# Two depthwise convolutions over eight cores: transfers and normalisations moved forward in the job order

## The edit

The loads of x halves 3, 4 and 5, of the first two 11x11 blocks and the steps that lay out the 11x11 taps stand at earlier jobs. The normalisation of first group 2 stands at job 8 where it stood at job 12, its statistics and one of group 3's are placed anew. The first normalisation's gathering and its writing of scale and bias are divided between ScalarE and VectorE; 5 of 6 channels are gathered before the last channel's statistics. In the first two jobs the low part of x precedes the differences. In later jobs with a normalisation, its moments come behind other work of VectorE, and near the last first job a clear of a block moves on either side of other GpSimd work.

```diff
--- before.py
+++ after.py
@@ -62,7 +62,7 @@
 T_RING = 2
 Y_RING = 2
 AHEAD = 2
-NORM_STEPS = 13
+NORM_STEPS = 9
 SCALE_STEPS = 5
 
 
@@ -192,7 +192,7 @@
 
 
 
-NORM1_AT = {g: AT[(FIRST, g, 0)] - AHEAD - (1 if g == 1 else 2) for g in range(1, GROUPS)}
+NORM1_AT = {g: AT[(FIRST, g, 0)] - AHEAD - {1: 1, 2: 6, 3: 2}[g] for g in range(1, GROUPS)}
 NORM2_AT = {g: AT[(FIRST, g, CG - 1)] + (1 if g == 0 else 2) for g in range(GROUPS)}
 NORM_AT = {**{(FIRST, g): n for g, n in NORM1_AT.items()}, **{(SECOND, g): n for g, n in NORM2_AT.items()}}
 NORMS = [(FIRST, 0)] + sorted(NORM_AT, key=lambda x: NORM_AT[x])
@@ -203,7 +203,7 @@
 
 SPREAD = NORMS[1:]
 
-MEASURED_AHEAD = {1: (2, 2, 2, 1, 1, 1), 2: (4, 4, 3, 2, 1, 1), 3: (10, 8, 6, 4, 2, 1)}
+MEASURED_AHEAD = {1: (2, 2, 2, 1, 1, 1), 2: (4, 4, 3, 3, 2, 1), 3: (10, 6, 6, 4, 2, 1)}
 MEASURED_AT = {}
 for g, n in NORM1_AT.items():
     for c in range(CG):
@@ -213,7 +213,7 @@
 STORED_AT = {}
 for h in range(2, X_HALVES):
     STORED_AT.setdefault(AT[(SECOND, h // 2, CH * (h % 2) + CH - 1)] + 2, []).append(h)
-LOADED_AT = {1: [2], 2: [3], 7: [4], 9: [5]}
+LOADED_AT = {1: [2], 2: [3, 4], 3: [5]}
 LAST = GROUPS - 1
 assert X_RING == 2 * LAST
 CHANNEL_STORED_AT = {AT[(SECOND, 0, c)] + 2: c for c in range(CG)}
@@ -383,6 +383,8 @@
         parts1_ready = sem("parts1_ready")
         parts2_ready = sem("parts2_ready")
         norm_chain = sem("norm_chain")
+        first_gathered = sem("first_gathered")
+        first_written = sem("first_written")
         parts_gathered = sem("parts_gathered")
         moments_ready = sem("moments_ready")
         variance_raised = sem("variance_raised")
@@ -577,6 +579,13 @@
                     queue.dma_start(padded[c0:c1, at:at + each * f1.period],
                                     rows1[start + c0:start + c1, held].rearrange("p l n -> p (l n)")).then_inc(stored, 16)
 
+        def gathered_part(q, c0, c1):
+
+            count = min(2, HALVES - 2 * q)
+            at = sum(min(2, HALVES - 2 * p) for p in range(q)) * CG * 6
+            held = gathered[:, at:at + count * CG * 6].rearrange("p (k c n) -> p k c n", c=CG, n=6)
+            return held[:, :, c0:c1, :], part1[B * q:B * q + B, 0:count, c0:c1, :]
+
         block = ctx.enter_context(nc.Block())
 
         @block.sync
@@ -628,22 +637,20 @@
                                 load_second(sp, N_EARLY + b, BAND_ORDER)
                     elif next_in_block(k) is not None:
                         load_second(sp, next_in_block(k), BAND_ORDER)
-                if n == 4:
+                if n == 1:
+                    sp.wait_ge(padded1_stored, 16 * 9)
+                for h in LOADED_AT.get(n, []):
+                    if h == X_RING - 2:
+                        sp.wait_ge(padded2_stored, 16 * 2)
+                        sp.wait_ge(toep2_zeroed, 1)
+                        for k in range(T_RING):
+                            load_second(sp, k, BAND_ORDER)
+                    load_x(h)
+                if n == 1:
                     sp.wait_ge(w2_lo_ready, 2)
                     for e, size in enumerate((f2.plane, size2)):
                         sp.dma_start(padded2[:, e * f2.plane:e * f2.plane + size], padded2_tile[QUARTER * e:QUARTER * e + C, 0:size]
                                      ).then_inc(padded2_stored, 16)
-                if n == 5:
-                    sp.wait_ge(padded2_stored, 16 * 2)
-                    sp.wait_ge(toep2_zeroed, 1)
-
-                    load_second(sp, 0, BAND_ORDER)
-                if n == 6:
-                    load_second(sp, 1, BAND_ORDER)
-                if n == 1:
-                    sp.wait_ge(padded1_stored, 16 * 9)
-                for h in LOADED_AT.get(n, []):
-                    load_x(h)
                 if n in CHANNEL_LOADED_AT:
                     c = CHANNEL_LOADED_AT[n]
                     h, at = 2 * LAST + c // CH, c % CH
@@ -742,18 +749,21 @@
                                         ).then_inc(residual_added, 1)
 
             for n in range(len(JOBS)):
+                def clear(b):
+                    pool.wait_ge(conv_done, FIRST_JOBS[-2] + 1)
+                    nc.gpsimd.memset(toep1[:, 0, b * f2.block:(b + 1) * f2.block].bitcast(F32), 0.0).then_inc(idle_cleared, 1)
+
+                if n == LAST_FIRST:
+                    clear(0)
                 for k in transposed_during(n):
                     differences(k)
-                if n == LAST_FIRST:
-
-                    pool.wait_ge(conv_done, FIRST_JOBS[-2] + 1)
-                    for b in range(LATE_BLOCKS):
-                        nc.gpsimd.memset(toep1[:, 0, b * f2.block:(b + 1) * f2.block].bitcast(F32), 0.0).then_inc(idle_cleared, 1)
+                if n == 0:
+                    nc.gpsimd.memset(toep2[:].bitcast(F32), 0.0).then_inc(toep2_zeroed, 1)
+                    pool.wait_ge(toep2_zeroed, 1)
                 if not adds_on_vector(n):
                     add_residual(n)
-                if n == 1:
-                    nc.gpsimd.memset(toep2[:].bitcast(F32), 0.0).then_inc(toep2_zeroed, 1)
-                    pool.wait_ge(toep2_zeroed, 1)
+                if n == LAST_FIRST:
+                    clear(1)
 
         @block.scalar
         def _(act):
@@ -765,7 +775,8 @@
                 if c == 0 and (conv, g) in SPREAD:
                     act.wait_ge(norm_written, (SPREAD.index((conv, g)) + 1) * BANDS)
                 elif c == 0:
-                    act.wait_ge(norm_chain, (NORMS.index((conv, g)) + 1) * NORM_STEPS)
+                    act.wait_ge(norm_chain, NORM_STEPS)
+                    act.wait_ge(first_written, 2)
                 if n > 0:
 
                     act.wait_ge(xt_ready, n)
@@ -913,7 +924,16 @@
             idle_rows = slice(B * (BANDS - 1), P)
             zeros = bass.AP(xt, B * (BANDS - 1) * N_T * B + AT_EVEN * B, [[N_T * B, B], [0, 8 * BANK]])
             nc.scalar.activation(acc[idle_rows].rearrange("p k n -> p (k n)"), zeros, ACT.Copy).then_inc(acc_zeroed, 1)
+            act.wait_ge(parts1_ready, 2 * (CG - 1))
+            for q in range(BANDS):
+                nc.scalar.activation(*gathered_part(q, 0, CG - 1), ACT.Copy).then_inc(first_gathered, 1)
+            act.wait_ge(parts1_ready, 2 * CG)
+            for q in range(2):
+                nc.scalar.activation(*gathered_part(q, CG - 1, CG), ACT.Copy).then_inc(first_gathered, 1)
             root(0)
+            act.wait_ge(norm_chain, NORM_STEPS - 2)
+            for q in range(2, BANDS):
+                nc.scalar.activation(norm1[B * q:B * q + B, 0, :], small[:, 6:8], ACT.Copy, scale=small[:, 0:1]).then_inc(first_written, 1)
             for n in range(AHEAD):
                 normalise(n)
                 high_inner(n)
@@ -941,15 +961,18 @@
 
             for n in range(len(JOBS)):
                 spread = NORMS_AT[n]
-                if not copied_ahead(n):
+                if not copied_ahead(n) and n != LAST_FIRST + 2:
                     copy_middle(n)
                 if n + AHEAD in JUST_NORMED:
                     normalise(n + AHEAD)
                 for x in spread:
-                    if x[0] == FIRST:
+                    if x[0] == FIRST and waits_for_own(n):
                         gather(*x)
                 if n + AHEAD + 1 not in JUST_NORMED:
                     normalise(n + AHEAD + 1)
+                if n == 0:
+                    lay_taps2()
+                    high_taps2()
                 if copied_ahead(n + 1):
                     copy_middle(n + 1)
                 if waits_for_own(n):
@@ -964,8 +987,12 @@
                 else:
                     high_inner(n + AHEAD)
                     for x in spread:
+                        if x[0] == FIRST:
+                            gather(*x)
                         deviation(*x)
                     high_outer(n + AHEAD)
+                    if n == LAST_FIRST + 1:
+                        copy_middle(n + 1)
                     if n > 0 and is_first(n - 1):
                         statistics2(n - 1)
                 for x in spread:
@@ -973,19 +1000,13 @@
                 for x in NORMS_AT.get(n + 1, []):
                     if x[0] == SECOND and x[1] > 0:
                         gather(*x)
-                if n == 1:
-                    lay_taps2()
-                if n == 2:
-                    high_taps2()
 
         @block.vector
         def _(dve):
             done = [0]
 
-            def normalisation(conv, g):
-
-                f = NORMS.index((conv, g))
-                parts_ready, norm = (parts1_ready, norm1) if conv == FIRST else (parts2_ready, norm2)
+            def normalisation():
+
                 done[0] = 0
 
                 def link(ins):
@@ -993,24 +1014,20 @@
                     ins.then_inc(norm_chain, 1)
 
                 def settle():
-                    dve.wait_ge(norm_chain, f * NORM_STEPS + done[0])
-
-                dve.wait_ge(parts_ready, (g + 1) * (2 * CG))
+                    dve.wait_ge(norm_chain, done[0])
+
```

(49 more changed lines are left out.)

## What the kernel has to compute

```python
x = x + conv31x31(_gn(x), weight) + bias        # x: 32 x 192 x 56 x 56, f32
x = x + conv11x11(_gn(x), kernels)              # kernels: 192 x 11 x 11
# kernels = weights @ relu(1 - |coord - grid| / radius), from 4 points
# _gn: (v - mean) / sqrt(var + 1e-5) over 6 channels and the whole image
```

## Where the time went without the edit

| | |
|---|---|
| time, median of 3 (lowest, highest) | 488.44 us (485.87, 489.99) |
| profiled execution, its own time | 485.85 us |
| span of its slowest core (of 8: 481.4 to 484.2) | 484.2 us |
| mean granted TensorE clock | 0.975 on that core |
| TensorE matmul busy | 424.1 us (88%) |
| VectorE busy | 402.9 us (83%) |
| GpSimd busy | 311.9 us (64%) |
| ScalarE busy | 282.1 us (58%) |
| DMA: moved | 86.36 MB, 178 GB/s over the span |

### Its profile

The page is one execution under the profiler, slowest core; times in us unless marked ns, Lnnn a source line. Parts: engine busy times, 40 slices in busy tenths (PEclk is TensorE's granted clock), DMA queues, the critical chain, the costliest instruction groups (busy, mean ns, idle before and its releaser), DMA issues.

```text
span 484.2 us, 9355 instructions; the slowest of 8 cores (481.4 to 484.2 us)
## 1 busy us (share of the span) xinstructions
PE 424.1 (88%) x3096; PEld 402.7 (83%) x3096; DVE 402.9 (83%) x451; ACT 282.1 (58%) x498; POOL 311.9 (64%) x199
## 2 busy tenths in 40 slices
PE   0079999988988996999999997999999998878984
PEld 0069999988987996999899996999999998766773
DVE  5774479786769968999999998999999957869996
ACT  6351545768566555747765568486666453785530
POOL 9675384577567736688779776778777753813330
PEclk9999999999899998899999999899999998989998
DMA  7696969999999998999999999999979920361522
GB/s 189 153 205 157 240 182 173 206 201 204 192 222 185 214 207 198 225 188 217 217 207 222 192 218 183 189 254 188 181 138 245 193 48 3 69 198 31 173 117 114
DMA packets 124932, 86.36 MB, mean 178 GB/s; under 512 B 68452, under 2 KB 120804, under 8 KB 123732
## 3 DMA queue, kind: packets, MB, share of 16 engines
q1 hardware_dynamic: 124456, 85.74, 84.3%
q10 hardware_dynamic: 428, 0.02, 0.1%
HBM read 73.34 MB, written 12.40 MB: 177 GB/s over the span
## 4 chain that ended last, share of the span: by engine, by line
PE 35%; SPq 16%; DVE 15%; issue 14%; ACT 7%; POOL 7%; DMA 5%; DVEq 0%; ACTq 0%; POOLq 0%
PE acc L1298 35%; SPq L556 15%; DMA raw<-x 5%; DVE xt L1074 3%; DVE acc L1104 3%; POOL xt L731 2%; DVE raw L1125 2%; DVE x_lo L1084 1%; DVE yt L1115 1%; POOL xt L724 1%; DVE x_lo L1089 1%; ACT images L772 1%; POOL xt L728 1%; DVE part L1062 1%; POOL raw L741 1%
## 5 line engine op out<-in xcount | busy, mean ns | idle before, releaser
L1298 PE MATMUL acc<-x_hi,toep 128*112 128x224 f32 (+3 forms) x2064 | 413.5, 299 | 53.4 <-DVE x_lo L1084 40.4
L1298 PEld LDWEIGHTS acc<-x_hi,toep 128*112 128x112 f32 x2064 | 327.8, 186 | 70.0 <-issue 60.8
L1298 PE MATMUL acc<-x_lo,toep 128*112 128x224 f32 (+4 forms) x1032 | 309.2, 300 | 0.0
L1298 PEld LDWEIGHTS acc<-x_lo,toep 128*112 128x112 f32 x1032 | 192.4, 186 | 4.4
L798 ACT ACTIVATE x_hi<-xt 128x960 fp32r<-128x960 f32 (+1 forms) x48 | 57.7, 1203 | 71.4 <-POOL xt L729 59.3
L731 POOL TENSOR_TENSOR xt<-xt 128x960 f32<-128x960 f32 x24 | 54.4, 2266 | 59.8 <-DVE xt L1074 57.9
L724 POOL TENSOR_TENSOR xt<-xt 128x960 f32<-128x960 f32 x20 | 45.3, 2264 | 66.6 <-DVE xt L1074 66.6
L741 POOL TENSOR_TENSOR raw<-yt,raw 128x896 f32<-128x896 f32 x24 | 73.9, 3078 | 22.1 <-DVE yt L1115 21.6
L1089 DVE TENSOR_TENSOR x_lo<-xt,x_hi 128x960 fp32r<-128x960 f32 (+1 forms) x48 | 78.8, 1642 | 11.0 <-ACT x_hi L798 11.0
L772 ACT ACTIVATE images<-raw,norm 128x896 f32<-128x896 f32 x48 | 55.4, 1154 | 38.6 <-DVE xt L1074 36.4
L1104 DVE TENSOR_TENSOR acc<-acc,yt 128x896 f32<-128x896 f32 x48 | 51.8, 1079 | 19.3 <-PE acc L1298 17.6
(11 more groups left out here) (86 smaller groups left out, 198.8 us busy)
## 6 DMA issues: line engine op xcount, KB each, us to landing
toep<-padded SPq DMA_DIRECT2D x20, 460.0 KB
toep<-padded SPq DMA_DIRECT2D x24, 368.0 KB
toep<-padded SPq DMA_DIRECT2D x20, 390.0 KB
toep<-padded SPq DMA_DIRECT2D x24, 312.0 KB
out<-raw SPq DMA_DIRECT2D x5, 1344.0 KB, 6.1
toep<-padded SPq DMA_DIRECT2D x20, 310.0 KB
toep<-padded SPq DMA_DIRECT2D x24, 248.0 KB
toep<-padded SPq DMA_DIRECT2D x48, 117.0 KB
```

The source lines that it names most:

```text
L1298: last = nc.tensor.matmul(dst, matrix(n, w, part), src[:, cols].rearrange("p (j b) -> p j b", b=B), start=(m == matrices[0][0] and part == ...
```

## On the chip

The kernel now needs 0.71% more time.

The changed kernel takes 491.39 us (median of 11 runs, 490.15 to 492.86); the kernel before, run beside it, takes 488.43 us. The ratio is 1.0071, 95% interval [1.0047, 1.0095]: slower by 3 us, where 484 us had been forecast.

What follows compares the result with a forecast made beforehand. The sum and order of transfers were taken to bind from 80 to about 175 us. 488.4 - 4 (transfers) - 0.7 (start) - 1 (tail) = 482.7, put at 484 us for overlapping gains, 8 times in 10 within 478 to 491.

Steps and rivals of the forecast that it cites:

- what x ahead of block 5 costs, and when it returns: Queue ahead of job 5: 7 us of x before its block delay job 5 by some 5 us, returned by job 12.
- the 4 us of gain: Transfers moved ahead of 80 us: of 6.4 us of empty DMA room from 40 to 80 us, 4 counted as gained.
- that the missing loads return time: Full DMA stretch after 80 us: loads no longer there return job 5's delay of some 5 us by job 12.
- The start: Before the first matmul: halved gather copies and writes, earlier low part bring it 1.5 us earlier; full DMA leaves 0.7.
- The tail and the rest: Last stretch: a clear and the moments leave the path, 1 us by estimate.
- the terms of start and tail: Two gains subtracted in the forecast sum: 0.7 us at the start and 1 us in the tail.
- The strongest way to the other side: Jobs 5 to 8 starved 7 us by x, VectorE-bound later stretch returns half: 492 us; slower by over 1% had 0.16.

## Review

### Why the prediction was wrong

The forecast was 484 us (478 to 491); the kernel takes 491.4 us, 3 us more than the kernel before.

**The main cause.** Two groups of moved work each cost time, and together they cost more than the start and the tail gain. With only the statistics and the normalisation of first group 2 put back at their old jobs the kernel took 487.2 us, a ratio of 0.995 to the kernel before where the full change has 1.007: that work, done early, costs 5 to 6 us. With the transfers put back as well it took 483.6 us against 488.8, a ratio of 0.989: the early transfers cost another 3 us, less surely, as the two intervals overlap slightly ([0.992, 0.999] and [0.984, 0.994]). The early normalisation needs the two halves of x that the early transfers bring, and no run has it without them; so its 5 to 6 us are shown only together with the waits that those transfers make.

**How the transfers cost time.** Two halves of x and two blocks, 3.5 MB, were moved to where 1.4 MB of room stood empty: from 40 to 80 us the DMA moved 222 GB/s where it had moved 186, and 36 GB/s over 40 us are 1.4 MB. The other 2.1 MB, 10 us of transfers at 200 GB/s, pushed back the blocks of jobs 4 and 5. TensorE waited 4.8 and 4.9 us for them, and job 6 started 12.6 us late. With transfers and normalisation put back to their old jobs, the wait before job 4 was gone, the one before job 5 was 0.7 us, and job 6 started 0.1 us early. With x moved one job further down, the waits moved one job down too (5.7 and 5.5 us before jobs 5 and 6) and the time was 489.9 us.

**The failing step: what x ahead of block 5 costs, and when it returns.** The prediction had job 5 late by some 5 us, everything returned by job 12, and 4 us gained in the end. It had counted the transfers that do not fit (17 us of them against 6.4 us of room, so 10.6 us too many) but charged only half. In the changed kernel job 5 started 11.4 us late and job 12 10.6 us late (6.1 us with the statistics and the normalisation back), and the 4 us of gain are a loss of about 3 us. The waits alone were 9.7 us. A further 3 us came from TensorE itself: jobs 4 and 5 took 13.6 and 13.1 us where they took 11.4 and 12.2. These three stretches of the changed kernel's slowest core are job 4, job 5 and most of job 6; the last three columns are granted clock, DMA share and GB/s:

```profile
88.00:101.50 13.50, 13.50 (x108) 13.40 (x108) 3.99 (x3) 7.41 (x17) 4.38 (x4) 0.82 1.04 209
...
106.70:120.00 13.30, 13.26 (x113) 13.29 (x114) 7.04 (x9) 5.28 (x11) 7.37 (x5) 0.88 1.05 194
121.00:132.00 11.00, 10.89 (x105) 10.74 (x104) 10.89 (x15) 5.96 (x14) 3.41 (x2) 1.00 1.03 199
```

After 7.3 us idle TensorE ran at a mean of 0.82, a mixture of its levels of 1.2 and 2.4 GHz, and after 5.2 us idle at 0.88; with work at hand throughout it was granted 1.00. The Trainium skill, "TensorE: Matmul & The Clock Gate", Why this matters for your kernels, advises against idle gaps between bursts of matmuls, to avoid drops of throughput in mid-kernel; the trace agrees. The prediction priced the idle time and not this.

**The step that was left out: statistics and normalisation at jobs 4 to 8.** The prediction gave them no term and no reason for it, and by the runs above they are the larger loss, 5 to 6 us. The traces show two waits for it: behind the statistics of two channels ahead of a transpose, which comes 2.8 us later for them, TensorE waited 2.4 us inside job 8, and behind the scale work ahead of a copy 2.4 us inside job 12. The clock adds to them: job 8 took 15.4 us where it took 11.5 with that work back, at a granted clock of 0.89 on five of eight cores. That these are the whole share is not shown. With the statistics alone early it took 488.6 us.

**What was right: that the missing loads return time.** With the transfers early and the normalisation at its old job, job 6 started 11.2 us late, job 15 2.0 us and the last job 0.5 us; only the return by job 12 was too soon. Before job 14 the kernel before had waited 4.1 us because VectorE waited for x until 175 us (median of the cores); with x early that wait is gone. But a queue that runs freer later can only give back what the DMA had taken.

**The start was near in size, and right in its fate.** The first matmul was forecast 1.5 us earlier and came 1.67 us earlier on the slowest cores (1.1 us by the medians). That the full DMA would eat much of it was right: alone, the changed start put jobs 1 to 5 2.2 to 2.4 us forward, kept 0.6 us of it by job 15 and 0.1 us by the last job, and its time, 486.7 us, is within the uncertainty of the kernel before (0.998 [0.994, 1.002]).

**The tail and the rest were undersized.** With transfers and normalisation back, the change gains 1.1% (0.989 [0.984, 0.994]), 5.4 us, where the terms of start and tail had 1.7. The trace places two pieces of it: the waits before and inside job 26, 2.9 us together, are 1.4 us, and that before job 41 is 1.1 us where it was 2.7. Most of the gain stays unplaced: in the two traces the last job starts only 1.0 us earlier than before, and the time rests on four executions. How much of it is the tail and how much the placing of the 11x11 taps was not taken apart.

**The strongest way to the other side** named 492 us by jobs 5 to 8 starved by 7 us, of which VectorE returns half. The direction was right and had been given too small a chance, but the nearness of its number is luck: 13.6 us were lost by job 6 and 7 of them returned, the early statistics and normalisation, which it did not name, cost 5 to 6 us, and the start and the tail gained some of it back.

### What to carry to other kernels

Before moving a transfer forward, add up the bytes against the room that stands empty at the new place, and charge everything over it, in full, to the first job that waits behind it in the queue: here 10.6 us did not fit and the waits were 9.7 us. A wait of several microseconds also costs clock on the job after it. Give work that is moved to another engine's busy jobs a term of its own, even where that engine is not the bottleneck: here statistics and scale work of a few microseconds, set ahead of a transpose and a copy, cost 5 to 6 us. A later return is only as large as the waits that the transfer had caused at its old place, and only if the engines that must catch up have not been given other work in the same jobs. A gain at the start is worth what is left of it at the next wait on a full queue: look for that wait first.

### What the runs showed of the hardware

After waits of 7.3 and 5.2 us in the middle of a busy stretch, the next 108 matmuls of 224 and 192 columns took some 13.5 and 13 us at mean granted clocks of 0.82 and 0.88, where 11.4 us are usual: about 2 and 1.5 us on top of the waits. Shorter waits did it as well: in the kernel before, job 7 took 13.0 us (median) at 0.78 to 0.88 after waits of 2.0 to 3.9 us. With large x loads (10.75 KB a row) among the blocks (208 to 736 bytes a row) the queue moved 222 GB/s with the DMA share at 1.00, and with fewer of them 199 GB/s at 1.08: which suggests that bytes in long rows cost the queue less. And the cores differ: waits before job 4 in one execution were 2.9 to 7.3 us by core, though no core exchanges data with another.
